# Product-key experts on one core: weights masked on GpSimd, their sum from the 16 sorted maxima, VectorE's loop of one tile

### Which function is being tuned?

```python
# H, QD, K, PK = 8 heads, 64, 16, 64 keys a side;  N = PK * PK
q = layernorm((h @ Wq.T + bq).reshape(b, s, H, QD))
q0, q1 = q[..., :32], q[..., 32:]
s0 = einsum('bshq,eq->bshe', l2norm(q0), l2norm(keys0))
s1 = einsum('bshq,eq->bshe', l2norm(q1), l2norm(keys1))
sc0, ix0 = top_k(s0, K)
sc1, ix1 = top_k(s1, K)
cs = (sc0[..., :, None] + sc1[..., None, :]).reshape(b, s, H, K * K)
ci = (ix0[..., :, None] + ix1[..., None, :]).reshape(b, s, H, K * K)
fs, pos = top_k(cs, K)
fi = take_along_axis(ci, pos, axis=-1)
w = softmax(fs, axis=-1)
inner = einsum('bsd,bshkd->bshk', h, expert_down[fi])
out = einsum('bshk,bshko->bso', gelu(inner) * w, expert_up[fi])
```

### What was edited?

VectorE no longer masks the exponentials. GpSimd multiplies `cw2` itself (TAKEN or a finite candidate) with `ce`, in two parts (32 slots and the other 19 places), before it folds them; the factor TAKEN is divided out again where ScalarE and VectorE scale the turned weights, and the finite values of those not taken vanish beside 2^100. The sum comes from the 16 sorted maxima `cm`: ScalarE takes their exponentials `em` at the end of its body (`powers_best`), and VectorE sums 16 numbers per head in the next body (`total`). The order changes too: VectorE does `add_up`, `total` and `norm_x` ahead of `best`; GpSimd does `blocks` ahead of `root_q`, `root_x` ahead of `sums`, and `root_n` ahead of `numbers`. `skewed` now has a loop body of one tile (VectorE, TensorE, SyncE); GpSimd and ScalarE, which alternate between two buffers `act`, keep two (`skewed_pairs`). Each gate memset of VectorE gets a column of its own.

```diff
@@ -1258,30 +1258,34 @@
...
-        def iterations(body):
-
-            return [*range(HEAD, LOOP)], [*range(LAST, TILES + 2)]
-
         def skewed(eng, body):
-            before, behind = iterations(body)
-            for i in before:
+            for i in range(HEAD, LOOP):
+                body(i)
+            with eng.Fori(LOOP, LAST) as i:
+                body(i)
+            for i in range(LAST, TILES + 2):
+                body(i)
+
+        def skewed_pairs(eng, body):
+
+            for i in range(HEAD, LOOP):
                 body(i, i % 2)
             with eng.Fori(LOOP // 2, LAST // 2) as g:
                 for k in range(2):
                     body(2 * g + k, k)
-            for i in behind:
+            for i in range(LAST, TILES + 2):
                 body(i, i % 2)
         def has(i, ahead):
@@ -1379,11 +1383,15 @@
                 def weights(t):
-                    pool.wait_ge(S["w_raw"], t + 1)
-                    merge(wraw, wraw[:, :, SLOTS:C], S["w_step"], 2 * t + 1, S["w_whole"])
+                    pool.wait_ge(S["cand_exp"], t + 1)
+                    nc.gpsimd.tensor_tensor(wgs[:, :, :], cw2[:, :, 0:SLOTS], ce[:, :, 0:SLOTS], ALU.mult)
+                    nc.gpsimd.tensor_tensor(wgm[:, :, :], cw2[:, :, SLOTS:C], ce[:, :, SLOTS:C], ALU.mult).then_inc(S["w_masked"], 1)
+                    pool.wait_ge(S["w_masked"], t + 1)
+                    merge(wgs, wgm, S["w_step"], 2 * t + 1, S["w_whole"])
                     pool.wait_ge(S["w_whole"], t + 1)
+                    pool.wait_ge(S["w_sum"], t + 1)
                     after(pool, S["w_T"], t)
-                    nc.gpsimd.tensor_tensor(wgt[:, :, :], wraw[:, :, 0:SLOTS], wsum[:, :].unsqueeze(2).to_broadcast([P, H, SLOTS]),
+                    nc.gpsimd.tensor_tensor(wgt[:, :, :], wgs[:, :, :], wsum[:, :].unsqueeze(2).to_broadcast([P, H, SLOTS]),
                                             ALU.mult).then_inc(S["w_ready"], 1)
                 def sums(t):
@@ -1391,7 +1399,8 @@
                     pool.wait_ge(S["n_rstd"], t + 1)
                     pool.wait_ge(S["sv_ready"], t + 1)
-                    after(pool, S["w_raw"], t)
+                    after(pool, S["ranked"], t)
+                    after(pool, S["cand_exp"], t)
                     nc.gpsimd.tensor_tensor(svs[:, :, :], sv[:, :, :], nrm[:, :].unsqueeze(2).to_broadcast([P, R, K]), ALU.mult).then_inc(S["svs_ready"], 1)
                     pool.wait_ge(S["svs_ready"], t + 1)
                     candidates(nc.gpsimd, cand, svs).then_inc(S["cand_ready"], 1)
@@ -1422,18 +1431,18 @@
                     if has(i, -1):
                         experts(i - 1)
                         weights(i - 1)
-                    if has(i, 1):
-                        root_q(i + 1)
-                    if has(i, 0):
-                        sums(i)
                     if has(i, -2):
                         blocks(i - 2, k)
+                    if has(i, 1):
+                        root_q(i + 1)
                     if has(i, 2):
                         root_x(i + 2)
                     if has(i, 0):
+                        sums(i)
+                    if has(i, 1):
+                        root_n(i + 1)
+                    if has(i, 0):
                         numbers(i)
-                    if has(i, 1):
-                        root_n(i + 1)
                 nc.gpsimd.memset(c15[:, :], 1.5)
                 nc.gpsimd.memset(eps[:, :], EPS)
                 nc.gpsimd.memset(mhalf[:, :], -0.5)
@@ -1602,12 +1611,17 @@
                     after(a, S["onehots"], t)
                     nc.scalar.activation(fi[:, :], ps_iT, ACT.Copy, scale=1.0 / TAKEN).then_inc(S["fi_c"], 1)
                     a.wait_ge(S["w_T"], t + 1)
-                    nc.scalar.activation(w2[:, 0, :], ps_wT, ACT.Copy, scale=UPSCALE).then_inc(S["w_part"], 1)
+                    nc.scalar.activation(w2[:, 0, :], ps_wT, ACT.Copy, scale=UPSCALE / TAKEN).then_inc(S["w_part"], 1)
                 def powers(t):
                     a.wait_ge(S["cand_ready"], t + 1)
-                    after(a, S["w_raw"], t)
+                    after(a, S["w_masked"], t)
                     nc.scalar.activation(ce[:, :, :], cand[:, :, :], ACT.Exp).then_inc(S["cand_exp"], 1)
+
+                def powers_best(t):
+                    a.wait_ge(S["cm_ready"], t + 1)
+                    after(a, S["w_add"], t)
+                    nc.scalar.activation(em[:, :, :], cm[:, :, :], ACT.Exp).then_inc(S["best_exp"], 1)
                 def one_hots(t):
@@ -1646,7 +1660,8 @@
                         root_n(i + 1)
                     if has(i, 0):
                         gelus(i, k)
-                skewed(a, body)
+                        powers_best(i)
+                skewed_pairs(a, body)
             @block.vector
             def _(v):
@@ -1681,11 +1696,11 @@
                 v.wait_ge(S["k_T"], 1)
                 nc.vector.tensor_copy(kblk[:, :], ps_k).then_inc(S["k_blk"], 1)
-                PF, PT, PH = 3, 13, 2
-
-                def gate(st):
-
-                    st.mark(nc.vector.memset(gates[:, 1:2], 0.0))
+                PF, PT, PH = 3, 11, 2
+
+                def gate(st, column):
+
+                    st.mark(nc.vector.memset(gates[:, column:column + 1], 0.0))
                 def norm_x(t):
                     f = Steps(v, S["f_step"], PF * t)
@@ -1735,33 +1750,33 @@
                 def rank(t):
                     st = Steps(v, S["t_step"], PT * t + 5)
                     v.wait_ge(S["cand_ready"], t + 1)
-                    gate(st)
+                    gate(st, 5)
                     for h in range(H):
                         last = nc.vector.max(cm[:, h, 0:8], cand[:, h, :])
                     st.link(last)
-                    gate(st)
+                    gate(st, 6)
                     for h in range(H):
                         last = nc.vector.match_replace(cw[:, h, :], cm[:, h, 0:8], cand[:, h, :], TAKEN)
                     st.link(last)
-                    gate(st)
+                    gate(st, 7)
                     for h in range(H):
                         last = nc.vector.max(cm[:, h, 8:16], cw[:, h, :])
-                    st.link(last)
-
-                    after(v, S["fi_masked"], t)
-                    gate(st)
+                    last.then_inc(S["cm_ready"], 1)
+                    v.wait_ge(S["cm_ready"], t + 1)
+
+                    after(v, S["w_masked"], t)
+                    gate(st, 8)
                     for h in range(H):
                         last = nc.vector.match_replace(cw2[:, h, :], cm[:, h, 8:16], cw[:, h, :], TAKEN)
                     last.then_inc(S["ranked"], 1)
-                    v.wait_ge(S["ranked"], t + 1)
-                    v.wait_ge(S["cand_exp"], t + 1)
-
+                    assert st.n == PT - 5, st.n
+
+                def total(t):
+                    v.wait_ge(S["best_exp"], t + 1)
                     after(v, S["w_ready"], t)
-                    nc.vector.scalar_tensor_tensor(wraw[:, :, :], cw2[:, :, :], TAKEN, ce[:, :, :], ALU.is_equal, ALU.mult).then_inc(S["w_merged"], 1)
-                    v.wait_ge(S["w_merged"], t + 1)
-                    st.link(nc.vector.tensor_reduce(wsum[:, :], wraw[:, :, :], AX.X, ALU.add))
-                    nc.vector.reciprocal(wsum[:, :], wsum[:, :]).then_inc(S["w_raw"], 1)
-                    assert st.n == PT - 5, st.n
+                    nc.vector.tensor_reduce(wsum[:, :], em[:, :, :], AX.X, ALU.add).then_inc(S["w_add"], 1)
+                    v.wait_ge(S["w_add"], t + 1)
+                    nc.vector.reciprocal(wsum[:, :], wsum[:, :]).then_inc(S["w_sum"], 1)
                 def hots(t):
                     h = Steps(v, S["h_step"], PH * t)
@@ -1775,7 +1790,7 @@
                     for e in range(BY_ACT[0]):
                         last = nc.vector.tensor_scalar(oh_lo[:, e, :], lo[:, :], float(e), None, ALU.is_equal)
                     v.wait_ge(S["w_part"], t + 1)
-                    h.link(nc.vector.scalar_tensor_tensor(w2[:, 1, :], ps_wT, UPSCALE, w2[:, 0, :], ALU.mult, ALU.subtract))
+                    h.link(nc.vector.scalar_tensor_tensor(w2[:, 1, :], ps_wT, UPSCALE / TAKEN, w2[:, 0, :], ALU.mult, ALU.subtract))
                     for e in range(HI):
                         last = nc.vector.tensor_tensor(w_hi[:, e, :, :], w2[:, :, :],
                                                        oh_hi[:, e:e + 1, :].to_broadcast([HC, SPLIT, F]), ALU.mult)
@@ -1792,13 +1807,15 @@
                     after(v, S["stored"], 16 * t)
                     nc.vector.tensor_tensor(o[:, :], ps_o, xr[:, :], ALU.add).then_inc(S["o_ready"], 1)
-                def body(i, k):
+                def body(i):
+                    if has(i, -2):
+                        add_up(i - 2)
+                    if has(i, -1):
+                        total(i - 1)
+                    if has(i, 2):
+                        norm_x(i + 2)
                     if has(i, 0):
```

(38 more changed lines are left out.)

### What does the profiler show before the change?

The page is one execution under the profiler, slowest core; times in us unless marked ns, Lnnn a source line. Parts: engine busy times, 40 slices in busy tenths (PEclk is TensorE's granted clock), DMA queues, the critical chain, the costliest instruction groups (busy, mean ns, idle before and its releaser), DMA issues.

```text
span 3756.2 us, 87186 instructions
## 1 busy us (share of the span) xinstructions
PE 2321.1 (62%) x25233; PEld 1754.2 (47%) x25233; DVE 2784.5 (74%) x18305; ACT 1498.1 (40%) x4473; POOL 1619.3 (43%) x4292
## 2 busy tenths in 40 slices
PE   9995776677664555435555555555555555555554
PEld 3444665567654433323444444444444444444443
DVE  0005998571111778767999999999999999999997
ACT  0002332231111444335555555555555555555553
POOL 0002333233785444534444444444444444444443
PEclk9997777896887665655555555555555555555555
DMA  8661222311332001010000000000000000000000
GB/s 330 276 268 48 67 70 63 74 60 45 72 73 45 28 26 30 26 34 5 8 7 7 7 7 7 7 7 7 7 7 7 7 7 7 7 7 7 7 7 8
DMA packets 164271, 167.93 MB, mean 45 GB/s; under 512 B 42981, under 2 KB 148759, under 8 KB 159961
## 3 DMA queue, kind: packets, MB, share of 16 engines
q1 hardware_dynamic: 146745, 147.99, 11.9%
q0 software_dynamic: 17312, 17.92, 2.5%
HBM read 130.64 MB, written 35.18 MB: 44 GB/s over the span
## 4 chain that ended last, share of the span: by engine, by line
DVE 48%; issue 6%; PE 1%; ACT 0%; DVEq 0%; POOL 0%; DMA 0%; SPq 0%; POOLq 0%; ACTq 0%
DVE pr_oh_lo L1776 8%; DVE pr_si L1719 5%; DVE pr_si L1731 5%; DVE pr_sw L1721 5%; DVE pr_sv L1715 4%; DVE pr_sv L1726 4%; DVE pr_cw L1754 3%; DVE pr_cw L1744 3%; DVE pr_oh_hi L1774 2%; DVE pr_cm L1748 2%; DVE pr_w_hi L1780 2%; DVE pr_cm L1740 2%; DVE pr_wraw L1760 1%; DVE pr_wsum L1762 1%; DVE pr_w L1778 1%
## 5 line engine op out<-in xcount | busy, mean ns | idle before, releaser
L1508 PE MATMUL pr_ps<-pr_w_hi,pr_oh_lo 128*32 128x8 f16 x16640 | 269.4, 205 | 296.1 <-DVE pr_o L1793 279.0
L1508 PEld LDWEIGHTS pr_ps<-pr_w_hi,pr_oh_lo 128*32 128x32 f16 x16640 | 264.7, 158 | 312.8 <-DVE pr_w_hi L1780 300.0
L1776 DVE TENSOR_SCALAR pr_oh_lo<-pr_lo 128x256 f16<-128x256 uint16 x1560 | 304.1, 271 | 0.0
L1477 PE MATMUL pr_ps<-pr_kblk,pr_qT 128*128 128x256 f32 x520 | 243.2, 648 | 56.4 <-ACT pr_qT L1583 56.4
L143 PE MATMUL em_ps<-em_x,em_w 128*128 128x512 f32 x576 | 252.4, 597 | 8.8 <-DMA em_x<-in_x_main 8.8
L1469 PE MATMUL pr_ps<-pr_ident,pr_q 128*128 128x128 f32 x260 | 72.4, 433 | 295.2 <-ACT pr_q L1577 295.2
L1477 PEld LDWEIGHTS pr_ps<-pr_kblk,pr_qT 128*128 128x128 f32 x520 | 163.6, 330 | 117.7 <-ACT pr_qT L1583 82.5
L1619 ACT ACTIVATE pr_apart<-pr_lo,pr_minus 128x256 f16<-128x256 uint16 x520 | 214.1, 498 | 2.2 <-DVE pr_lo L1771 0.4
L1524 PE MATMUL pr_ps<-pr_up,pr_gblk 128*128 128x128 f32 x520 | 122.4, 409 | 147.7 <-POOL pr_gblk L1416 147.7
L174 DVE SCALAR_TENSOR_TENSOR em_tokT<-em_ps,em_bias,em_pos 128x512 f32<-128x512 f32 x16 | 12.0, 751 | 259.4 <-PE em_ps L132 251.8
L1731 DVE FIND_INDEX8 pr_si<-pr_sv,pr_sw 128x8 uint32<-128x64 f32 x1040 | 203.3, 218 | 0.0
(11 more groups left out here) (326 smaller groups left out, 7376.6 us busy)
## 6 DMA issues: line engine op xcount, KB each, us to landing
em_x<-in_x_main SPq DMA_DIRECT2D x16, 2560.0 KB, 13.5
em_x<-in_x_main SPq DMA_DIRECT2D x16, 1536.0 KB, 7.2
mx_w_e<-in_w_ffn SPq DMA_DIRECT2D x16, 578.0 KB, 4.1
a_x<-h SPq DMA_DIRECT2D x64, 130.0 KB
a_xr<-h SPq DMA_DIRECT2D x64, 130.0 KB
h<-a_h SPq DMA_DIRECT2D x64, 130.0 KB
em_x<-in_x_main SPq DMA_DIRECT2D x16, 512.0 KB, 4.0
h<-em_tok POOLq DMA_DIRECT2D x16, 260.0 KB, 10.0
```

Source lines behind the costliest of these rows:

```text
L1477: last = nc.tensor.matmul(ps_s[:, j // 2, (j % 2) * 256:(j % 2 + 1) * 256], qT[:, j, :], kblk[:, :], start=True, stop=True)
L1508: last = nc.tensor.matmul(ps_w[g * 32:(g + 1) * 32, u * HI * SPLIT:(u + 1) * HI * SPLIT], oh_lo[:, :, c], w_hi[:, :, :, c].rearrange("p a ...
L1776: last = nc.vector.tensor_scalar(oh_lo[:, e, :], lo[:, :], float(e), None, ALU.is_equal)
```

### How long did it take before?

| what | value |
|---|---|
| time, median of 3 runs | 3764.28 us (3760.68 to 3765.39) |
| the profiled execution | 3758.02 us, span 3756.2 us |
| VectorE (DVE) busy | 2784.5 us, 74% of the span |
| TensorE (PE) busy | 2321.1 us, 62% |
| GpSimd (POOL) busy | 1619.3 us, 43% |
| ScalarE (ACT) busy | 1498.1 us, 40% |
| chain that ended last | DVE 48%, issue 6%, PE 1% of the span |
| instruction transfers from 2800 to 3400 us (19 tiles) | 48, 0.39 MB |

### What was predicted before the run?

VectorE bounded the last stage before; after the change a closed loop through GpSimd and ScalarE would, at about 30.3 us a tile against 31.3: 62 tiles x 1.0 = 64 us less, 3700 us, range 3640 to 3780.

### Faster or slower?

Run time went down by 4.2%.

| | before | after |
|---|---|---|
| time, median of 4 runs | 3762.68 us | 3604.78 us (3602.95 to 3606.36) |
| ratio | | 0.958 (95% interval 0.9563 to 0.9596) |
| span of the profiled execution | 3756.2 us | 3604.7 us |
| VectorE busy | 2784.5 us | 2603.5 us |
| one tile of the last stage | 31.34 us | 28.75 us |

A forecast was written before the change was run, and what follows sets the result against it.

The forecast's parts named there:

- The loop: VectorE's jump back in the last stage: halving the body to about 20 KB keeps it resident, 30 stalls less, about 70 us.
- VectorE's floor of 29.1 us a tile, near 3638 us: Last stage: after both savings VectorE alone would come to about 29.1 us a tile, near 3638 us.
- two savings, 55 and 70 us: VectorE, last stage: masking and wide sum replaced by a narrow sum, 55 us over 65 tiles; 30 stalls less, about 70.
- The closed path through GpSimd: Last stage: a loop of one tile through GpSimd's steps and ScalarE's one-hots, 30 us; likeliest period about 30.3 us.
- experts and weights: Term of the closed path, GpSimd's products including the masking it takes over: 5.4 + 1.5 us.
- the blocks: Term of the closed path, GpSimd's blocks, now done before the query root: 3.3 us.
- the sum of 30 us: Closed path: numbers 2.6, experts and weights 5.4 + 1.5, blocks 3.3, root 1.4, through ScalarE's one-hots 13.8, norm's root 2.

### Why was the prediction wrong?

The forecast was 3700 us (3640 to 3780); the kernel took 3604.8.

**Main cause of the result.** Before, VectorE set the pace of the last stage with 31.34 us a tile: 29.9 us of work and, in the mean, 1.45 us of standing at the ends of its bodies (2.69 us at the jump of its loop, 0.21 us between the two tiles of a body). The change takes some 4.4 us a tile off it: 1.45 us there, 0.88 us of mask and wide sum (583 and 578 ns against 276 for the narrow sum), and 2.04 us of one-hots (6.67 us from `lo` to the start of `w_hi` before, 4.63 after), whose code it does not touch but beside which GpSimd no longer works. VectorE would then need some 27.0 us; a closed path through GpSimd, ScalarE and TensorE, which it does not take part in, holds the tile at 28.75 us, and the rest stands in VectorE's trace as waits (1.4 us for the scatter, 0.3 us for the output). 2.59 us a tile on some 62 tiles are about the 158 us. Step by step on the chip: with the loop of one tile alone the kernel took 3688.7 us (76 less), with the new order as well 3659.3 us (29 less), and with the weights on GpSimd and the sum over 16 maxima 3604.8 us (55 less). The kernel before took 3762.7 to 3766.5 us beside these runs, so each step is good to some 4 us.

**The loop: right.** The prediction took the 2.69 us of "issue" at every second tile for a loop body of 41 KB that is fetched at each jump, and gave about 70 us for a body of half the size. Alone it brought 75.5 us, and from 1720 to 3600 us the transfers on the instruction queue fell from 152 to 10 with it, and to 18 after the whole change. The Trainium skill ("Runtime: NRT & Kernel Launch", "Instruction fetch mechanics") says that a taken jump to code outside a window of two pages of 16 KiB waits for a fetch; the traces agree, with a stall for 41 KB and none for about 20 KB. In the finished kernel the gain is smaller: with only VectorE's loop put back to two tiles it took 3650.1 us, 45 more, as part of the stall falls into waits that VectorE has there anyway.

**VectorE's floor of 29.1 us a tile, near 3638 us: wrong, and the step that set the low end.** The prediction took VectorE alone to need that long, and the tile came out shorter, at 28.75 us, with VectorE waiting 1.7 us of it. (Its two savings, 55 and 70 us on some 62 tiles, are 2.0 us, which makes 29.3 us rather than 29.1.) The sum counted what the diff removes and held every other instruction at its old duration. But the one-hots took 347 ns (`oh_hi`) and 272 ns (`oh_lo`) in the mean, up to 542, while GpSimd worked through their stretch, and take 222 and 227 ns, 236 at most, where it does not. With eight additions on GpSimd put into its idle stretch, 4.6 us a tile that nothing waits for, VectorE's one-hot stretch grew from 4.63 to 7.62 us and the kernel went to 3754.6 us (one run). So it is the work beside them, and the gain of 2.04 us comes from the order of GpSimd's and VectorE's bodies, which the forecast looked at only for what it might cost. The Trainium skill ("SBUF — State Buffer", "SBUF: two separate sides") says that VectorE and GpSimd have one pair of SBUF ports in common, and that of a GpSimd instruction and a VectorE instruction in a two-port mode the one that starts first holds it for its whole length while the other is blocked. These traces fit that: the shortest one-hots last nearly the same in both kernels (210 and 219 ns), and the long ones come with GpSimd's work. That it is this port is not shown, as the records hold neither a port nor a mode.

**The closed path through GpSimd: right in kind, too long in size.** It was forecast that the root of the norms, the numbers, the products for experts and weights, the blocks, the root of the queries and ScalarE's one-hots would close a loop of one tile and set the pace, at 30.3 us. The chain of waits after the change runs along just these, at 28.75 us. Two terms were mis-sized: experts and weights were put at 6.9 us and took 6.4 (2917.80 to 2924.21 us), since each of the two 256-wide products takes 0.73 us, where one took 0.99 beside VectorE's mask; and the blocks were put at 3.3 us, with a wait of 0.8 us in it that did not return, and took 2.6. Another 0.3 us was added to the sum of 30 us with no reason stated. These make 1.5 us; in all, 30.3 against 28.75 us is 1.55 us on 62 tiles, 96 us: the whole miss of the forecast value.

**A cost that the forecast did not see.** The new order puts the row statistics at the start of VectorE's body, right behind the use of the old row, and the load in between takes 1.8 us. With the loop and the order but the weights still on VectorE, that was 1.42 us of waiting a tile, which ate most of what the faster one-hots gave. In the whole change the wait does not show, because the wait for the scatter and the two early sums cover it. With the numbers moved off the closed path again it came back as 1.27 us a tile, and the kernel was slower (3629.0 us); with the row freed earlier on top of that the kernel took 3585.0 us. So two limits lie close together in the changed kernel: shortening the closed path alone made it slower. Freeing the row alone was not run. What sets the 28.4 us a tile of that last kernel was not pursued.

### What carries over to other kernels?

When the order of engines changes, price the instructions that do not move as well: look in the trace at what ran beside them, and at the spread between their shortest and their longest duration, which says what they cost undisturbed. An "issue" wait at the same place in every pass of a loop, with instruction transfers to match, makes a body of half the size worth trying. Before moving an instruction to the start of a body, look for the load that the end of the body before releases.

### What did the runs show of the hardware that I had not expected?

- GpSimd's elementwise work in a stretch that nobody waits for is not free: 4.6 us of it a tile cost VectorE 3.0 us of one-hots a tile, and the kernel 150 us (one run).
- The slowing goes both ways: GpSimd's product of 128x256 took 1.04 us in the mean where it ran beside VectorE's mask, in the kernel before as with the new order and loop, and 0.73 us where the mask was gone.
- The stall at a jump depends on more than the number of tiles in the body: 2.69 us in one piece in the kernel before, 2.0 and 1.85 us in two pieces with the changed body of two tiles, at five and six instruction transfers a pass.
